# Attention and feed-forward layer on one core: transposed scores 13 units behind the scores, and the row's later stages 36 to 42 steps earlier

### Which function is being tuned?

```python
def layer(x):                                  # x: 16 x 512 x 256, float32
    n = layernorm(x)
    q, k, v = (split_heads(n @ W + b) for W, b in ((Wq, bq), (Wk, bk), (Wv, bv)))
    att = softmax(where(causal, q @ k.T / sqrt(16), -inf))
    y = merge_heads(att @ v) @ Wo + bo
    x = x + layernorm(y) * gamma + beta
    h = layernorm(x)
    h = relu(s0 * (concat([h, -h]) @ sign(k0))) * 2
    h = relu(s1 * (h @ sign(k1))) * 2
    return x + s2 * (h @ sign(k2))
```

### What was edited?

The transposed scores of a row begin 13 units after its scores, thus in the same iteration (unit 13 stands at step 52), and go over into the next one. For that the maxima are made, transposed, copied and put under the queries by halves of the heads, each half by four DMAs in place of one for all. The last product with v stands at step 60 of iteration r+1 (row r) instead of 89, the division at step 72 instead of step 14 of the next iteration, the first layer at step 20 of iteration r+2 instead of 62, and q, k, v of row r in iteration r-1 at steps 56 to 76 instead of 11 to 31 and 91. x is transposed in psV and waits for the copy of the first half's maxima. The preparation of the first layer's weights on DVE moves from the end of iteration -1 to iteration 1. A helper `due(rows, step, at)` gives the row for which a position stands at this step; positions over 96 belong to the iterations behind. Waits are adapted to the new order.

```diff
-        STEPS, MIX_AT = 96, 62
+        STEPS, MIX_AT, LAG = 96, 20, 13
...
-        UNIT_AT = [4 + u * 81 // 19 for u in range(NS)]
-        PV_AT = [UNIT_AT[5 * g + 6] if 5 * g + 6 < NS else 89 for g in range(NG)]
-        X_AT, QK_AT, V_AT = (2, 5), (11, 18, 24, 31), (91, 92)
-        DIVIDE_AT, PROJECT_AT = (14, 15), (19, 24)
-        Y_STATS_AT, Y_CENTER_AT = (23, 24, 27, 28), (30, 31, 32, 33)
-        X1_AT, X1_STATS_AT = (34, 40, 43, 44), (35, 41, 44, 45)
-        Z_NORM_AT, Z_AT, FINISH_AT = (49, 49, 50, 50), (53, 57), (MIX_AT + 18, MIX_AT + 32)
-        MAX_AT = 87
...
+        UNIT_AT = [0, 6, 12, 16, 20, 24, 28, 32, 36, 40, 44, 48, 52, 56, 60, 64, 68, 73, 79, 86]
+        UNIT_AT += [STEPS + t for t in UNIT_AT]
+        PV_AT = [UNIT_AT[5 * g + 6 + LAG] for g in range(NG)]
+        MAX_AT = (44, 89)
+        X_NORM_AT, X_AT, QK_AT, V_AT = (30, 34, 37, 39), (50, 53), (56, 60, 64, 68), (72, 76)
+        DIVIDE_AT, PROJECT_AT = (168, 169), (171, 175)
+        Y_STATS_AT, Y_CENTER_AT = (174, 175, 178, 179), (182, 183, 184, 185)
+        X1_AT, X1_STATS_AT = (187, 189, 191, 193), (188, 190, 192, 194)
+        Z_NORM_AT, Z_AT, FINISH_AT = (198, 198, 199, 199), (204, 208), (MIX_AT + 18, MIX_AT + 32)
...
+        def transposed_unit(rows, par, k):
+
+            return (rows[0], par, k - LAG) if k >= LAG else (rows[1], 1 - par, k + NS - LAG)
...
         def x_bank(an, k):
 
-            if past(an, 1):
-                return psC[:, 2, :]
-            return psC[:, 2 - k, :] if past(an) else psA[:, k, :]
+
+            return psV[:, :] if past(an) else psA[:, k, :]
...
-            def shift(a, par):
-                sp.wait_ge(s_mT, a + 1)
-                sp.dma_start(qS[par][SHIFT_ROWS, :, :], mT[:, :]).then_inc(s_shift, 16)
+            def shift(a, par, half):
+
+                sp.wait_ge(s_mT, 2 * a + half + 1)
+                for n in range(NT):
+                    sp.dma_start(qS[par][SHIFT_ROWS, half * HP // 2:(half + 1) * HP // 2, n * P:(n + 1) * P],
+                                 mT[n * 3 * HP:(n + 1) * 3 * HP, :]).then_inc(s_shift, 16)
...
+                    for half in range(2):
+                        at = MAX_AT[half] + 5
+                        row = due(own, step, at)
+                        if row is not None:
+                            shift(row, parity(par, at), half)
...
-                    if a is not None and step == MAX_AT + 7:
-                        max_rows(a)
...
+                    for half in range(2):
+                        row = due(own, step, MAX_AT[half] + 5)
+                        if row is not None:
+                            max_rows(row, half)
...
             def x_transposed(an, k):
                 if k == 0:
                     pe.wait_ge(ln1.s_out, NT * (an + 1))
...
+                    if past(an):
+                        pe.wait_ge(s_mT, 2 * an - 1)
...
-            def max_transposed(a):
-                pe.wait_ge(s_mparts, a + 1)
-                if past(a):
-                    pe.wait_ge(s_o, NG * a)
-
-                o = psV[0:2 * 3 * H, :].bitcast(f16)
-                for n in range(NT):
-                    last = pe.transpose(o[:, n * P:(n + 1) * P],
-                                        mparts[:, n:n + 2, :, :, :].rearrange("q n e r h -> q (n e r h)"), identh[:, :])
-                last.then_inc(s_mTps, 1)
+            def max_transposed(a, half):
+                pe.wait_ge(s_mparts, 2 * a + half + 1)
+                if half:
+                    pe.wait_ge(s_o, NG * a + 1)
+                elif past(a):
+                    pe.wait_ge(s_o, NG * (a - 1) + 3)
+                pe.transpose(psV[0:NT * 3 * HP, :].bitcast(f16)[:, 0:P],
+                             mparts[:, :, :, :, :].rearrange("q n e r h -> q (n e r h)"), identh[:, :]).then_inc(s_mTps, 1)
 
             def scores_t(b, par, u):
                 g, v = u // 5, u % 5
-                if u == 0:
-                    pe.wait_ge(s_shift, 16 * (b + 1))
+                if u % (NS // 2) == 0:
+                    pe.wait_ge(s_shift, 64 * (2 * b + 1 + u // (NS // 2)))
...
-                    if a is not None and step == MAX_AT + 6:
-                        max_transposed(a)
...
+                    for half in range(2):
+                        row = due(own, step, MAX_AT[half] + 4)
+                        if row is not None:
+                            max_transposed(row, half)
...
-                    if not looped and i == -1 and step == 95:
+                    if not looped and i == 1 and step == 2:
                         w0_difference()
```

More of the change, by code:

```diff
@@ L390, in iteration @@
                 for step in range(STEPS):
[L391 to L397, removed]
+                    if cr is not None and step == FINISH_AT[0] + 1:
+                        store(cr, 1 - par, 0)
@@ L398, in iteration @@
+                    if cr is not None and step == FINISH_AT[1] + 1:
+                        store(cr, 1 - par, 1)
+                    if xn is not None and step == X_AT[1] + 1:
                         sp.wait_ge(s_xT, 2 * xn)
                         sp.dma_start(x_in[:, :, :], xv[xn]).then_inc(s_x, 16)
[L400 to L403, removed]
+                    for g in range(NG):
+                        row = due(own, step, PV_AT[g] + 2)
+                        if row is not None:
+                            pack(row, parity(par, PV_AT[g] + 2), g)
@@ L404, in iteration @@
                     if b is not None:
[L405 to L410, removed]
+                        if step == 64:
+                            if past(b, 1):
+                                sp.wait_ge(s_out, 32 * (b - 1))
+                            sp.dma_start(x1[1 - par][:, :, :], xv[b]).then_inc(s_res, 16)
@@ new lines, in iteration @@
+                        if step == 65:
+                            outputs_back(b, 1 - par)
+                        if step == 66:
+                            recips_out(b, 1 - par)
+                        if step == 68:
+                            recips_back(b, 1 - par)
+                    for half in range(2):
[3 more added lines that the diff above has]
+                            shift(row, parity(par, at), half)
@@ L411, in iteration @@
+                    if an is not None and step == QK_AT[3] + 3:
                         stack(an, 1 - par, 0)
                         stack(an, 1 - par, 1)
[L413 to L416, removed]
             run(sp, iteration)
@@ L473, in iteration @@
                 for step in range(STEPS):
[L474 to L485, removed]
+                    row = due(own, step, Y_STATS_AT[-1] + 1)
+                    if row is not None:
+                        rstd(lny, row)
+                    row = due(own, step, Z_NORM_AT[0] - 2)
+                    if row is not None:
+                        rstd(ln2, row)
+                    if past(an) and an is not None and step == X_NORM_AT[1] + 1:
+                        rstd(ln1, an)
+                    for k in range(NS):
+                        if step == UNIT_AT[k]:
+                            if a is not None and k % 5 in (0, 2):
+                                diagonal(a, heads(k // 5, k % 5 // 2))
+                            row, rpar, u = transposed_unit(own, par, k)
+                            if row is not None:
+                                triangle(row, rpar, u)
                     for n in range(NT):
-                        if c is not None and step == 19 + 4 * n:
+                        if b is not None and step == 76 + 3 * n:
                             if n == 0:
-                                pool.wait_ge(s_res, 16 * (c + 1))
-                                if not past(c):
+                                pool.wait_ge(s_res, 16 * (b + 1))
+                                if not past(b):
                                     pool.wait_ge(s_rows, 16 * 3)
-                            pool.tensor_tensor(x1[par][:, n, :], x1[par][:, n, :], beta_r, ALU.add).then_inc(s_xb, 1)
+                            pool.tensor_tensor(x1[1 - par][:, n, :], x1[1 - par][:, n, :], beta_r, ALU.add).then_inc(s_xb, 1)
             run(pool, iteration)
@@ L548, in pv_copy, with max_rows @@
                 act.activation(osum[g % 2][:, :], psV[:, :], ACT.Copy).then_inc(s_o, 1)
-            def max_rows(a):
-                act.wait_ge(s_mTps, a + 1)
-                if past(a):
[L553 to L556, removed]
+            def max_rows(a, half):
+                act.wait_ge(s_mTps, 2 * a + half + 1)
+                if past(a) or half:
+                    act.wait_ge(s_shift, 64 * (2 * a + half))
+                act.activation(mT[:, :], psV[0:NT * 3 * HP, :].bitcast(f16)[:, 0:P], ACT.Copy).then_inc(s_mT, 1)
             def z_high(c, k):
                 act.wait_ge(s_z, 2 * c + k + 1)
-                act.activation(zT[0][:, k, :], z_bank(), ACT.Copy).then_inc(s_zh, 1)
+                act.activation(zT[0][:, k, :], z_bank(c, k), ACT.Copy).then_inc(s_zh, 1)
```

(210 more changed lines are left out.)

115 lines of the change are left out of this document (41 added, 74 removed).

### What did one profiled run look like?

One profiled execution on the slowest core, in us unless ns is written; L12 is line 12 of the kernel. 1 busy time (PEld: TensorE's weight loads), 2 busy tenths in 40 slices (PEclk: granted clock), 3 DMA queues, 4 the chain that ended last, 5 costly groups with the idle time before them and its releaser, 6 DMA issues. The chain is left out here.

```text
span 1439.9 us, 27800 instructions
## 1 busy us (share of the span) xinstructions
PE 1299.4 (90%) x9810; PEld 642.7 (45%) x9810; DVE 941.4 (65%) x1813; ACT 757.6 (53%) x980; POOL 438.5 (30%) x708
## 2 busy tenths in 40 slices
PE   4565769999999999999999999999999999989898
PEld 2222324454545445454545445454545444444454
DVE  6856476867676676767576776767576775744351
ACT  2346465655656565656645565656646564635121
POOL 3224242324242332323232333323232332313100
PEclk9777779999999999999999999999999999999999
DMA  6201203030312203040312213030302112020200
GB/s 187 74 17 53 85 24 114 17 136 16 102 43 83 73 34 111 20 135 16 112 33 86 69 43 102 24 131 16 115 31 86 52 59 72 24 69 24 67 15 15
DMA packets 70372, 93.04 MB, mean 65 GB/s; under 512 B 11244, under 2 KB 41548, under 8 KB 70220
## 3 DMA queue, kind: packets, MB, share of 16 engines
q1 hardware_dynamic: 70220, 91.09, 19.3%
HBM read 36.97 MB, written 25.69 MB: 44 GB/s over the span
## 5 line engine op out<-in xcount | busy, mean ns | idle before, releaser
L532 ACT ACTIVATE probs<-psB,exp_scale 128x1024 f32<-128x1024 f32 x320 | 356.1, 1113 | 259.5 <-PE psB L1074 258.6
L1153 PE MATMUL psC<-h1h,w 128*128 128x512 f16 x1024 | 391.4, 382 | 5.7 <-issue 5.7
L1153 PE MATMUL psC<-h1l,w 128*128 128x512 f16 x1024 | 389.1, 380 | 0.0
L457 POOL TENSOR_SCALAR_AFFINE_SELECT probs<-probs 128x256 f32<-128x256 f32 (+1 forms) x448 | 195.7, 450 | 375.9 <-ACT probs L532 375.4
L465 POOL TENSOR_SCALAR_AFFINE_SELECT diag<-diag 128x1024 f32<-128x1024 f32 x128 | 140.3, 1096 | 400.0 <-ACT diag L540 400.0
L540 ACT ACTIVATE diag<-psA 128x1024 f32<-128x1024 f32 x118 | 120.9, 1024 | 118.5 <-PE psA L1010 118.0
L1094 PE MATMUL psV<-probs,vv 128*32 128x512 f32 (+3 forms) x2048 | 159.1, 453 | 5.2 <-POOL probs L457 5.2
L1153 PEld LDWEIGHTS psC<-h1h,w 128*128 128x128 f16 x1024 | 100.1, 98 | 141.7 <-issue 54.4
L796 DVE TENSOR_REDUCE rm_diag<-diag 128x8 f32<-128x1024 f32 x128 | 154.6, 1208 | 1.6 <-POOL diag L465 1.2
L1010 PE MATMUL psA<-kS,qS 64*128 64x128 f16 (+2 forms) x1648 | 118.6, 247 | 35.6 <-DVE rm_off L787 28.6
L843 DVE SCALAR_TENSOR_TENSOR h1l<-psC,h1h 128x512 f16<-128x512 f32 x128 | 86.7, 687 | 94.2 <-ACT h1h L565 93.5
(11 more groups left out here) (177 smaller groups left out, 1786.5 us busy)
## 6 DMA issues: line engine op xcount, KB each, us to landing
outs<-osum SPq DMA_DIRECT2D x64, 256.0 KB, 2.2
x_in<-in_L_attn_x SPq DMA_DIRECT2D x16, 512.0 KB, 6.0
qS<-qkh SPq DMA_DIRECT2D x32, 256.0 KB
kS<-qkh SPq DMA_DIRECT2D x32, 256.0 KB, 2.9
att<-outs SPq DMA_DIRECT2D x32, 256.0 KB
rsum<-recips SPq DMA_DIRECT2D x32, 256.0 KB
x<-in_L_attn_x SPq DMA_DIRECT2D x16, 512.0 KB, 6.9
out<-x SPq DMA_DIRECT2D x32, 256.0 KB, 2.2
```

The costliest lines, as they stand in the source:

```text
L457: last = pool.affine_select(out=d, in_=d, compare_op=ALU.is_ge, fill=0.0, base=0, pattern=[[0, d.shape[1]], [1, P]], channel_multiplier=-1)
L532: act.activation(probs[:, slot(par, u), :, :], psB[:, :, :], ACT.Exp, scale=exp_scale[:, 0:1]).then_inc(s_exp, 1)
L1153: last = pe.matmul(c_bank(m), w1[:, k, m * P:(m + 1) * P], h1[part][:, k, :], start=(k == 0 and part == 0), stop=(k == KF - 1 and part == 1))
```

### How fast was the old version?

| | before |
|---|---|
| median of 3 runs | 1449.5 us (1446.92 to 1450.89) |
| profiled execution, its own time | 1441.66 us |
| its span in the profile | 1439.9 us |
| PE busy in the span | 1299.4 us (90%), 9810 matmuls |
| DVE, ScalarE, Pool busy | 941.4 us, 757.6 us, 438.5 us |

### Faster or slower?

The edit cost 8.2% of the run time.

The kernel after takes 1568.96 us (median of 4 runs, 1566.73 to 1570.8) against 1449.97 us before: a ratio of 1.0821, 95% interval 1.0802 to 1.0841. It is 119 us slower. The profiled execution has a span of 1568.9 us, against 1439.9 us before. The two profiled executions thus lie 129 us apart and not 119: the one before took 1441.66 us, 8 us less than its median, and the one after 1570.62 us.

What follows compares the result with a forecast made beforehand. The matmul engine was taken to bound the steady stretch, latency the fill. 15 + 8 us saved against 14 us paid gave 9 us faster, 1440 us; range 1415 to 1466 us, chance of faster 0.52.

Steps and rivals of the forecast that it cites:

- 23 us saved in the fill: Fill: 15 us from second-layer products run where the engine idles, plus 8 us for a clock that rises sooner.
- a new chain in each row: Every row, first half's maxima from transposition to queries: about 1.0 us a row, 14 us for 14 rows.
- 1.0 us of wait for the first half's maxima: Each row: 0.7 us from a 4.0 us chain over its cover, with half a microsecond of ScalarE work possibly exposed.
- 3.3 us of cover: Each row: time between transposing the first half's maxima at step 48 and needing them under the queries at step 52.
- Its 4.0 us: Length of the maxima's chain in each row: copy on ScalarE, four DMA issues and a landing; 0.7 us of wait.
- the four issues: In the maxima's chain: four DMA issues at 0.44 us each, as for the output store, instead of one of 0.81 us.
- the landing, priced at 2.2 us: End of the maxima's chain: the DMA's landing under the queries, 2.2 us as for the output store.
- the two ScalarE instructions ahead of the copy: Unit 12, strongest contrary case: both lie ahead in full, chain 6.1 us, 39 us in all, about 1473 us; slower overall 0.35.
- 15 from the earlier second layer: Fill: some 42 second-layer pieces, 84 products at 0.18 us each, run where the engine idles, worth 15 us.
- 8 from the clock: Third iteration, in the fill: the clock rises sooner, 8 us, an estimate from the granted clock of 0.76.

### Why was the prediction wrong?

The prediction said 1440 us, 9 us faster: 23 us saved in the fill against 14 us for a new chain in each row. The kernel after takes 1569 us against 1450 us before.

- **The main cause is a term that the sum didn't have.** The division needs the reciprocals of the softmax sums, and these travel by DMA after the last product with v: outputs to DRAM 2.2 us, reciprocals to DRAM 4.7 us, the read that brings them back spread over their heads 7.1 us, with copies and issues 17.7 us from the packing of the sums to the projection. Before, PE had 18.7 us of other work in that time, from step 89 to step 115 (19 of the next iteration); the change puts the last product at step 60 and the projection at step 75, and leaves 12.8 us. So PE waits 4.9 us in each row. With the division not waiting for the reciprocals, and the softmax sums so left out, the changed kernel takes 1455 us: 114 of the 119 us are gone. The kernel before with only its division and projection five steps earlier takes 1532 us, 81 us more. The diff showed both distances, 26 steps and 15; the prediction priced the distance of the maxima and put nothing for this one.
- **The wait costs more than its length.** In a steady row of the kernel after, PE is idle for 4.9 us; the granted clock is then 0.50 for the next 5.6 us, and the first half of the projection takes 3.78 us instead of 1.99 us. By these rows about 2.8 us are lost at half clock in that row (an estimate, half of 5.6 us). It fits the run in which the division didn't wait for the reciprocals: there a row took 7.2 us less, 2.3 us more than the wait itself. The Trainium skill, in "TensorE: Matmul & The Clock Gate", section "What's actually happening", names two states, 1.2 and 2.4 GHz, and says that the throttled one is the default and that activity releases the throttle; the trace agrees, with the clock at 0.50 behind the gap and at 1.00 from 875 us on. With the gap filled by 22 products that nothing reads, the clock stayed at 1.00 there and the kernel took 1558 us, only 11 us less, while a second gap and a fall of the clock came up elsewhere. So what the clock alone costs over the whole kernel stays open.
- **The chain that was priced does not bind.** The prediction gave each row 1.0 us of wait for the first half's maxima, which go by DMA to the queries, with 3.3 us of cover from step 48 to step 52. Its step was misread, here and in the description of the change: counted from 0, unit 13 of the list stands at step 56, so the cover is eight steps, against seven before the change. In one steady row it is 5.95 us (930.97 to 936.92), against 4.0 us before (868.82 to 872.83), so this distance grew. The sum of the chain was off too. Its 4.0 us leave out the copy that they name (0.26 us); the four issues took 3.11 us and not 1.76; and the landing, priced at 2.2 us, fitted into the 1.4 us behind them. The trace shows 1.1 us of wait for that DMA in the whole run, in 3 times. The fear that the two ScalarE instructions ahead of the copy, 2.1 us together, would make each row wait 2.8 us falls with it: the copy began 0.9 us after the transposition was done.
- **The gain in the fill was about right.** 23 us were forecast (15 from the earlier second layer, 8 from the clock); the first layer of the first row starts 19.5 us earlier, at 181.1 instead of 200.6 us, and the time from the last row's first layer to the end is 42.9 us in both. Without the wait for the reciprocals it starts at 171.9 us, 28.7 us earlier. The clock did rise sooner, with 0.97 against 0.66 granted from 181.1 to 200.6 us. How the gain divides between the two terms wasn't measured, so the sum may be near by luck, and the profiled execution before was 8 us faster than its median.
- **The rest is in small waits.** With the long wait gone, the 15 row distances still take 40.6 us more than before, 2.7 us a row. PE's waits listed for two rows are 10.0 us there and 4.6 us before, the same 2.7 us a row. What grew are the waits for the second layer's rest, the exponentials, the copies of scores, of q and k and of x, and by 1.0 us the "issue" wait; that for the row maxima did not (1.4 against 2.2 us). Which step positions bring them wasn't tried. In the profiled executions they are larger than the 28.7 us won in the fill, and even without the reciprocals' wait the changed kernel was no faster (1454.72 against 1451.06 us, ratio 1.0029).

In short: 19.5 us saved in the fill, some 108 us paid for the shortened way to the division and the projection (the wait, the clock and what hangs on them), some 41 us for smaller waits; together +129 us between the two profiled spans.

### What carries over to other kernels?

When a stage is moved in a software pipeline, list every pair of producer and consumer whose distance the diff changes, turn steps into microseconds of the engine that does the filling, and hold each against the length of its chain; the pair whose distance shrinks most comes first, not the one that looks new. A gain in the fill is had once, a wait in the loop is paid once a row: 19.5 us against 15 times 9.9 us here. And a distance that looks idle often has no room: with the division and the projection four steps later the changed kernel took 1583 us, 14 us more, while the waits for the row maxima and for the PSUM bank of the projection grew by more than the wait for the division shrank.

### What did the runs show of the hardware?

- Landing times did not go by the bytes. The 256 KB of outputs landed in DRAM in 2.21 us, the 32 KB of reciprocals in 4.74 us, and the read that spreads these over their heads, the second of two transfers of 256 KB, in 7.14 us. The last two had company: the read of the outputs was issued just ahead of the reciprocals, and the copies of the next row's queries and keys right behind the spread read, with a DMA share of 1.05 from 866 to 869 us. How much is the pattern of a transfer and how much its company isn't shown. The Trainium skill, in "DMA: Bandwidth & Descriptors", section "Anatomy of one DMA — SWDGE (gpsimd) path", gives about 2.0 us of fixed cost and a part that grows with the bytes, for transfers issued by GpSimd; 256 KB would be 2.6 us by it, an estimate. The first of these transfers, issued by SyncE, lies near that; the other two do not, and for them the measurement decides.
- Once in two iterations, as often as the loop's body of two iterations comes round, PE and DVE stand with "issue" as the only reason: PE 9.9 us in 4 times after the change, 5.7 us in 4 times before it, DVE 9.8 and 7.2 us in 4 times. With 22 more products an iteration the waits on PE doubled to 20.1 us in 8 times, and those on DVE stayed (10.0 us in 4 times). What the engines wait for there isn't shown.
